# First attention's recurrence: prefix scans on VectorE against products with decay matrices on TensorE

### Which function is being tuned?

```python
def _wkv(k, v, time_decay, time_first):      # 16 heads of 64 channels
    ew = exp(-exp(time_decay)); u = time_first
    def step(carry, kv):                     # one token
        sa, sb = carry
        eu = exp(u + kt)
        num = sa + eu * vt
        den = sb + maximum(eu.sum(-1, keepdims=True), 1e-06)
        ek = exp(kt)
        new_sa = ew * sa + ek * vt
        new_sb = ew * sb + ek.sum(-1, keepdims=True)
        return (new_sa, new_sb), num / den
    ...
def _L0_attn_a_ref(x, ...):
    x_prev = x shifted by one token
    k = (x * mix_k + x_prev * (1 - mix_k)) @ Wk.T      # v likewise
    r = sigmoid((x * mix_r + x_prev * (1 - mix_r)) @ Wr.T)
    return r * _wkv(k, v, time_decay, time_first) @ Wo.T

x = x + _L0_attn_a_ref(_layernorm(x), ...)
x = x + _L0_ffn_ref(_layernorm(x), w1, b1, w2, b2)     # ternary weights
x = x + _L0_attn_b_ref(_layernorm(x), ...)
x = x + _L0_ffn_ref(_layernorm(x), w1, b1, w2, b2)
```

### Which lines change?

In a step the operands of the k, v and r projections change places, so that the tokens lie on the partitions (two chunks of 128). Each head has a decay matrix `dm` (128 x 128, with the current token's weight on its diagonal) and a matrix `em` from one chunk to the next; the weighted values and the key sums of a head, 64 columns and one, are multiplied by them on TensorE, and a state of 16 rows (`st`, spread to a block-diagonal form `sbd` by GpSimd) carries what lies before the step. VectorE divides by the 65th column and applies the gate; the gated chunk is transposed on TensorE and evacuated by ScalarE or VectorE for the output projection, which runs per chunk. The loop orders of all engines change with this. Every second ternary half goes to VectorE instead of 3 of 8 (the last eight stay with ScalarE), the staging area has three slots instead of four, and GpSimd's loads of x follow each tile's store. In DRAM the first ternary matrix lies tile by tile, so that a partition's part of a tile is one run of 8 KB instead of four of 2 KB.

```diff
+    t = np.arange(128)
+    lag = t[None, :] - 1 - t[:, None]
...
+        "c_later": (lag >= 0).astype(bfdt),
+        "c_lags": np.concatenate([np.maximum(lag, 0), lag + 128], axis=1).astype(np.float32),
+        "c_left": np.stack([255 - t, 127 - t], axis=1).astype(np.float32),
+        "c_past": np.broadcast_to(np.arange(256), (16, 256)).astype(np.float32),
+        "c_own": np.eye(16).astype(np.float32),
...
-    d["w1_t"] = A(inp["L0_ffn_w1"].T.astype(f))
+    w1 = inp["L0_ffn_w1"].T.astype(f).reshape(2, 4, 128, 8, 512)
+    d["w1_t"] = A(w1.transpose(3, 0, 2, 1, 4)).reshape(2048, 2048)
...
+         ("p65", [128, 2 * 1040], BF16), ("dm", [128, 2048], BF16), ("em", [128, 2048], BF16), ("pw", [16, 256], BF16),
+         ("st", [16, 1040], F32), ("sbd", [16, 1040], BF16), ("wq", [128, 1024], F32), ("tg", [128, 2048], BF16),
+         ("gT", [128, 1024], BF16), ("low", [128, 1024], FP8), ("stage", [128, 3072], F32),
+         ("onesw", [128, 128], F32), ("mixc", [128, 24], F32), ("ax", [128, 40], F32), ("wacc", [128, 32], F32),
+         ("hd", [128, 128], F32), ("left", [128, 32], BF16), ("hs", [16, 24], F32)]
...
-A_STEP_0 = (("k", 0, 0), ("k", 0, 1), ("k", 0, 2), ("k", 0, 3), ("v", 0, 0), ("v", 0, 1), ("r", 0, 0),
-            ("r", 0, 1), ("v", 0, 2), ("r", 0, 2), ("v", 0, 3), ("r", 0, 3))
-A_STEP = (("k", 0), ("k", 1), ("k", 2), ("k", 3), ("v", 0), ("o", 0), ("o", 1), ("o", 2), ("o", 3), ("r", 0),
-          ("v", 1), ("r", 1), ("v", 2), ("r", 2), ("v", 3), ("r", 3))
+A_STEP_0 = (("k", 0, 0), ("k", 0, 1), ("k", 0, 2), ("k", 0, 3), ("v", 0, 0), ("v", 0, 1), ("v", 0, 2), ("v", 0, 3),
+            ("r", 0, 0), ("r", 0, 1), ("r", 0, 2), ("r", 0, 3), ("t", 0, 0), ("o", 0, 0), ("o", 0, 1))
+A_STEP = (("k", 0), ("k", 1), ("k", 2), ("k", 3), ("t", -1), ("v", 0), ("v", 1), ("o", -2), ("o", -1),
+          ("r", 0), ("r", 1), ("v", 2), ("v", 3), ("r", 2), ("r", 3), ("t", 0), ("o", 0), ("o", 1))
...
-    w1v = dr["w1_t"].rearrange("(a p) o -> p a o", p=128)
+    w1v = dr["w1_t"].rearrange("(n p) (a o) -> p n a o", p=128, a=1)
...
-        return i >= 56 or i % 8 not in (0, 2, 5)
+        return i >= 56 or i % 2 == 1
...
+        def exchange(t):
+            if t < 12:
+                store(t)
+            if t < 10:
+                k = t % 6
+                e.wait_ge(S["d_r%d" % k], 16 * (t // 6 + 1))
+                e.dma_start(out=xa(t + 6), in_=xv_[:, t + 6, :]).then_inc(S["d_y%d" % k], 16)
+        def guard(n):
+            o = 32 + 16 * (n % 2)
+            e.wait_ge(S["v_z"], n + 1)
+            if n >= 2:
+                e.wait_ge(S["v_nq"], 3 * n - 3)
+            e.tensor_tensor(out=hd[:, o:o + 16], in0=hd[:, o + 64:o + 80], in1=neu,
+                            op=Alu.mult).then_inc(S["g_cz"], 1)
+            e.wait_ge(S["g_cz"], 2 * n + 1)
+            e.tensor_scalar(out=hd[:, o:o + 16], in0=hd[:, o:o + 16], scalar1=2e-6, scalar2=0.0, op0=Alu.add,
+                            op1=Alu.max).then_inc(S["g_cz"], 1)
+        a_root(e, 2)
+        a_root(e, 3)
         for gg in range(8):
+            guard(2 * gg)
+            guard(2 * gg + 1)
+            if gg == 1:
+                exchange(0)
+            if gg:
+                exchange(2 * gg - 1)
+            if gg < 6:
+                a_root(e, 2 * gg + 4)
+                a_root(e, 2 * gg + 5)
+            if gg:
+                exchange(2 * gg)
             if gg < 7:
-                a_root(e, 2 * gg + 2)
-                a_root(e, 2 * gg + 3)
-            if gg:
-                for t in (2 * gg - 2, 2 * gg - 1) if gg < 7 else ():
-                    store(t)
-                for t in (2 * gg + 4, 2 * gg + 5):
-                    k = t % 6
-                    if t < NCH:
-                        e.wait_ge(S["d_r%d" % k], 16 * (t // 6))
-                        e.dma_start(out=xa(t), in_=xv_[:, t, :]).then_inc(S["d_y%d" % k], 16)
+                e.wait_ge(S["v_as"], 3 * gg + 3)
+                e.wait_ge(S["p_an"], 6 * gg + 6)
+                e.tensor_tensor(out=heads(g["sbd"][:], 65), in0=heads(st[:], 65),
+                                in1=hs[:, 8:24].unsqueeze(2).to_broadcast([16, 16, 65]),
+                                op=Alu.mult).then_inc(S["g_sb"], 1)
...
         def proj(m, gg, j):
...
+            for ic in range(NIC):
+                o = 256 * ic + 128 * (j // 2)
+                i = e.matmul(a_bank(m, gg, j), xm[:, o:o + 128], proj_rhs(wi, ic, j % 2), start=(ic == 0),
+                             stop=(ic == NIC - 1))
+            i.then_inc(S[sem], 1)
...
-                for ic in range(NIC):
-                    o = 8192 * wi + 1024 * ic + 256 * j + 128 * half
-                    i = e.matmul(bank[:, 256 * half:256 * half + 256], W[:, o:o + 128],
-                                 xm[:, 256 * ic:256 * ic + 256], start=(ic == 0), stop=(ic == NIC - 1))
...
+        def numerators(gg, ci):
+            if ci == 0 and gg:
+                e.wait_ge(S["g_sb"], gg)
+            e.wait_ge(S["v_p"], 4 * gg + 2 * ci + 2)
+            if gg == 0 and ci == 0:
+                e.wait_ge(S["v_cst"], 4)
+            for j, (h0, h1) in enumerate(NDH):
+                n = pb[3 + j][:, 0:65 * (h1 - h0)]
+                if ci == 0:
+                    e.wait_ge(S["v_nq"], 6 * gg)
+                    if j and gg < 7:
+                        e.wait_ge(S["a_axt"], 2 * gg + 2 + j)
+                    if j == 0 and gg in (3, 4):
+                        e.wait_ge(S["v_wscale"], 2 * gg - 4)
+                elif gg < 7:
+                    e.wait_ge(S["v_as"], 3 * gg + j + 1)
+                else:
+                    e.wait_ge(S["v_nq"], 6 * gg + j + 1)
+                if gg:
+                    e.matmul(n, g["pw"][:, 128 * ci:128 * ci + 128], g["sbd"][:, 65 * h0:65 * h1], start=True,
+                             stop=False)
+                for h in range(h0, h1):
+                    nb = pb[3 + j][:, 65 * (h - h0):65 * (h - h0) + 65]
+                    if ci:
+                        e.matmul(nb, em[:, 128 * h:128 * h + 128], p65(0)[:, 65 * h:65 * h + 65], start=(gg == 0),
+                                 stop=False)
+                    m = e.matmul(nb, dm[:, 128 * h:128 * h + 128], p65(ci)[:, 65 * h:65 * h + 65],
+                                 start=(gg == 0 and ci == 0), stop=(gg == 0 or h == h1 - 1))
+                m.then_inc(S["p_an"], 1)
+        def states(gg):
+            e.wait_ge(S["v_p"], 4 * gg + 4)
+            for j, (h0, h1) in enumerate(NDH):
+                e.wait_ge(S["v_nq"], 6 * gg + j + 1)
+                for ci in range(2):
+                    m = e.matmul(pb[3 + j][0:16, 0:65 * (h1 - h0)], g["left"][:, 16 * ci:16 * ci + 16],
+                                 p65(ci)[:, 65 * h0:65 * h1], start=(ci == 0), stop=(ci == 1))
+                m.then_inc(S["p_as"], 1)
+        def g_transposes(t):
+            e.wait_ge(S["v_g"], t + 1)
+            a_bank_free(e, "t", t, 0)
+            for i in range(8):
+                o = 1024 * (t % 2) + 128 * i
+                m = e.transpose(a_bank("t", t, 0)[:, 128 * i:128 * i + 128], tg[:, o:o + 128], ident[:])
+            m.then_inc(S["p_tt"], 1)
...
+            if gg:
+                g_transposes(2 * gg - 1)
+            if gg < 7:
+                x_transposes(2 * gg + 2)
+                x_transposes(2 * gg + 3)
             if gg == 0:
                 e.wait_ge(S["d_wv"], 16)
             e.wait_ge(S["v_mv"], gg + 1)
             proj("v", gg, 0)
...
+            proj("v", gg, 1)
             if gg:
...
                 output(2 * gg - 1)
+                if gg in (3, 4):
+                    wsum(gg - 3)
                 e.wait_ge(S["v_mr"], gg + 1)
                 proj("r", gg, 0)
+                proj("r", gg, 1)
+                numerators(gg, 0)
+                proj("v", gg, 2)
+                proj("v", gg, 3)
             else:
...
+                proj("v", gg, 2)
+                proj("v", gg, 3)
+                numerators(gg, 0)
                 e.wait_ge(S["d_wr"], 16)
                 e.wait_ge(S["v_mr"], 1)
                 proj("r", gg, 0)
...
+                proj("r", gg, 1)
+            proj("r", gg, 2)
+            proj("r", gg, 3)
+            g_transposes(2 * gg)
+            if gg < 7:
+                states(gg)
+            if gg == 0:
+                numerators(0, 1)
+                e.wait_ge(S["d_wo"], 16)
+            output(2 * gg)
+            if gg:
+                numerators(gg, 1)
+        g_transposes(15)
         output(15)
...
+        def g_evac(t):
+            e.wait_ge(S["p_tt"], t + 1)
+            e.wait_ge(S["p_wo"], 2 * t)
+            e.activation(gT[:], a_bank("t", t, 0), Act.Identity, bias=0.0, scale=1.0).then_inc(S["a_gt"], 1)
...
+        e.activation(nlam, tdf[:, 0:16], Act.Exp)
+        e.activation(eu, tdf[:, 16:32], Act.Exp)
+        e.activation(hs[:, 2:3], hs[:, 0:1], Act.Exp).then_inc(S["a_dec"], 1)
+        e.wait_ge(S["v_cst"], 2)
+        for h in range(16):
```

(222 more changed lines are left out.)

214 lines of the change are left out of this document (52 added, 162 removed).

### What did one profiled run look like?

How to read it: one execution, slowest core, us unless ns; L and a number is a source line. 1 busy time by engine, 2 the same in 40 slices (tenths; PEclk the granted TensorE clock), 3 DMA queues, 4 the chain that set the end, 5 groups by cost and what they waited for, 6 DMA issues and landing times.

```text
span 1669.0 us, 27935 instructions; the slowest of 8 cores (1648.1 to 1669.0 us)
## 1 busy us (share of the span) xinstructions
PE 1506.5 (90%) x9237; PEld 826.5 (50%) x9268; DVE 1182.1 (71%) x2113; ACT 957.8 (57%) x1304; POOL 242.0 (14%) x272
## 2 busy tenths in 40 slices
PE   2788878876999999999998899989799999999999
PEld 2565556553344444444456566656444444444444
DVE  3676789987768777878755566655767777777774
ACT  4588878777655555555536444444346464646453
POOL 1010000001112121212101111101211212121210
PEclk9898888777899999999999999999899999999999
DMA  9999686564155555553355665554633434343423
GB/s 175 237 285 316 227 259 199 181 220 152 32 114 108 120 108 120 108 121 82 72 138 104 127 127 127 127 127 113 161 88 70 101 70 102 70 101 70 101 39 101
DMA packets 292718, 221.28 MB, mean 133 GB/s; under 512 B 240464, under 2 KB 240720, under 8 KB 292576
## 3 DMA queue, kind: packets, MB, share of 16 engines
q1 hardware_dynamic: 280352, 190.65, 44.5%
q0 software_dynamic: 12224, 28.84, 8.6%
HBM read 147.09 MB, written 31.46 MB: 107 GB/s over the span
## 4 chain that ended last, share of the span: by engine, by line
PE 69%; DVE 8%; ACT 8%; DMA 7%; issue 6%; SPq 0%; POOL 0%; DVEq 0%; ACTq 0%; POOLq 0%
PE pb L724 25%; PE pb L745 18%; PE pb L798 6%; PE pbf L745 6%; PE pb L667 2%; DMA w<-w_t 2%; DMA warena<-wr_t 2%; PE pbf L838 2%; PE pb L838 2%; PE pb L822 2%; PE pbf L854 1%; ACT w L970 1%; DMA kf<-kfT 1%; PE pb L854 1%; ACT kfT L1159 1%
## 5 line engine op out<-in xcount | busy, mean ns | idle before, releaser
L724 PE MATMUL pb<-w,xqT 128*128 128x512 fp8e4 x2048 | 454.1, 383 | 7.4 <-DVE hbuf L1482 4.9
L745 PE MATMUL pb<-w,hqT 128*128 128x512 fp8e4 x1504 | 408.6, 382 | 0.0
L724 PEld LDWEIGHTS pb<-w,xqT 128*128 128x128 bf16 x2048 | 199.7, 98 | 259.2 <-issue 41.1
L1104 ACT ACTIVATE hbuf<-hbuf 128x1024 f32<-128x1024 f32 x128 | 135.2, 1056 | 296.6 <-DVE hbuf L1482 292.6
L745 PEld LDWEIGHTS pb<-w,hqT 128*128 128x128 bf16 x1504 | 147.7, 98 | 180.0 <-issue 9.8
L745 PE MATMUL pbf<-w,hqT 128*128 128x512 fp8e4 x480 | 182.1, 379 | 0.0
L1098 ACT ACTIVATE hq<-hq,cst 128x1024 bf16<-128x1024 f16 x128 | 136.5, 1137 | 65.6 <-DVE hq L1515 65.6
L1109 ACT ACTIVATE sqjunk<-hbuf 128x1024 fp8e4<-128x1024 f32 x128 | 135.3, 1057 | 11.7
L1482 DVE SCALAR_TENSOR_TENSOR hbuf<-pb,fx,b1r 128x512 f32<-128x512 f32 x128 | 94.2, 747 | 60.2 <-PE pb L724 57.6
L1482 DVE SCALAR_TENSOR_TENSOR hbuf<-pb,warena 128x512 f32<-128x512 f32 x128 | 94.0, 747 | 52.2 <-PE pb L724 49.4
L798 PE MATMUL pb<-xnT,warena 128*128 128x256 bf16 x1024 | 120.2, 278 | 2.7 <-DVE am L1586 2.6
(11 more groups left out here) (235 smaller groups left out, 2312.2 us busy)
## 6 DMA issues: line engine op xcount, KB each, us to landing
w<-w_t SPq DMA_DIRECT2D x32, 1024.0 KB, 18.7
xt<-r_hbm SPq DMA_DIRECT2D x52, 512.0 KB, 4.7
w<-w_t SPq DMA_DIRECT2D x30, 512.0 KB, 9.0
stage<-w_t SPq DMA_DIRECT2D x28, 512.0 KB, 7.5
r_hbm<-xt SPq DMA_DIRECT2D x24, 512.0 KB, 3.2
y<-xt SPq DMA_DIRECT2D x15, 512.0 KB, 3.2
r_hbm<-xt POOLq DMA_DIRECT2D x8, 512.0 KB, 7.1
xt<-x POOLq DMA_DIRECT2D x8, 512.0 KB, 10.2
```

The lines of the kernel that those rows point to most:

```text
L724: m = e.matmul(pb[cb % 4][:], xqT[n % 2][:, 128 * ic:128 * ic + 128], W8[:, 4096 * cb + 512 * ic:4096 * cb + 512 * ic + 512], start=(ic == ...
L745: m = e.matmul(m2_bank(n, oh), hqT[:, 128 * hc:128 * hc + 128], W8[:, o:o + 512], start=(hc == 0), stop=(hc == 31))
L1104: e.activation(hj, hj, Act.Gelu).then_inc(S["a_gl"], 1)
```

### What were the times without the change?

| | before |
|---|---|
| measured time | 1659.78 us, median of 3 runs (1659.59 to 1661.71) |
| profiled execution, slowest core | span 1669.0 us |
| TensorE busy, matmul | 1506.5 us (90%) |
| VectorE busy | 1182.1 us (71%) |
| ScalarE busy | 957.8 us (57%) |
| GpSimd busy | 242.0 us (14%) |
| shares of the chain that ended last | PE 69%, DVE 8%, ACT 8%, DMA 7%, issue 6% |

### What did the forecast say?

The prediction took VectorE to bound steps 4 to 7 of the first attention, ScalarE and DMA steps 1 to 3. Savings of 16 us and 4 us, about 20 in all, gave 1640 us, range 1616 to 1662.

### Did it help?

Change in run time: +0.65%.

The changed kernel takes 1673.34 us (median of 7 runs) where the kernel before takes 1660.05 us in the same comparison: the ratio is 1.0065, 95% interval 1.0047 to 1.0083, so it is about 11 us slower. In two of the seven runs half of the cores ran at a lower granted clock and took about 100 us longer; the ratio leaves them out, and the median of the other five is 1671.29 us. The profiled execution has a span of 1670.2 us on its slowest core.

A forecast was written before the change was run, and what follows sets the result against it.

The forecast's parts named there:

- VectorE sets the pace of the second half: First attention, steps 4 to 7: VectorE works about 44 us of a 48.2 us step and so sets the pace.
- the scans' work goes off it: First attention: scans, 44.6 us, and the combinations behind them, 28.2 us, leave VectorE, 9.1 us a step.
- a gain for VectorE of 5 us in each of the first steps and 2 to 4 us in each of the later ones: First attention: VectorE keeps about 5 us a step in the first half, 2 to 4 in the second.
- from less work on VectorE to shorter steps: First attention: the work taken off VectorE shortens steps 4 to 7 by 16 us and steps 1 to 3 by 4 us.
- about 4 us off each of steps 4 to 7: Second half of the first attention: each step shortens by about 4 us, 16 us together.
- 1 to 2 us off each of steps 1 to 3: First half of the first attention, held by ScalarE and DMA: each step shortens by 1 to 2 us, 4 us together.
- two key sums and an evacuation: Work added to VectorE in each step of the first attention, at most 1.28 us each.
- seven more ternary halves: Work moved from ScalarE to VectorE: about 2 us each, or 3.5 us in each of steps 4 to 7.
- The start pays a little: Start of the first attention: building the decay matrices costs a little; longer runs in DRAM return it.
- The named way to the other side, 1672 us: First attention: short products and the carried state's loop stretch every step by 1 to 2 us, giving 1672 us; slower 0.16.
- 48 short products a step: TensorE: 65-column products about take back the projections' savings; in the slower case, their weight loads help stretch every step.
- the longer loop of the carried state: Slower case: a longer loop through TensorE, VectorE and GpSimd helps stretch every step by 1 to 2 us.

### Why was the prediction wrong?

1. **That VectorE sets the pace of the second half, and that the scans' work goes off it, is borne out, though no run took work off VectorE alone.** VectorE's busy time fell by 40 us (1182.1 to 1142.0). The prediction stated a gain for VectorE of 5 us in each of the first steps and 2 to 4 us in each of the later ones, 28 to 36 us. With the waits of point 2 taken away the kernel takes 1623.16 us, ratio 0.979 (0.9767 to 0.9814): without them the change is worth more than the 20 us forecast.

2. **The step that failed is the next one, from less work on VectorE to shorter steps.** The prediction took about 4 us off each of steps 4 to 7 and 1 to 2 us off each of steps 1 to 3. The 4 us do not follow from its own terms: 9.1 us off VectorE, less two key sums and an evacuation of at most 1.28 us each and less 3.5 us of ternary halves, leaves 1.8 us a step and a sum of about 11 us, not 20. But a smaller gain is not what was measured. The steps shortened by 7.9, 0.8, -3.9 and 0.3 us, and by 1.8, -7.2 and 4.7 us. The sum counted busy time and no order and no buffers, and the change rearranged both. The main cause of the slower kernel is three waits that came with the change, which the prediction put at nothing; each was shown by taking it away alone:
   - A tile of x is loaded right behind the store of the tile in the same buffer, in one queue of GpSimd, and its statistics are needed in the same step. VectorE waited 23.1 us for such loads, 12.5 at the longest. With the first two loads freed from the stores, the interval from the third to the fourth k product fell from 51.5 to 40.8 us and the ratio to the kernel before from 1.0065 to 0.998.
   - The gates of each step's first chunk are evacuated from PSUM by ScalarE, behind ternary halves in its order. TensorE's output projection waited 36.3 us for it. With VectorE doing it the ratio was 0.996.
   - Every second ternary half instead of 3 of 8 is VectorE's, with three staging slots instead of four, and ScalarE waited 36.2 us for the next halves to land where it had waited 9.4. With the old share alone it waited 11.4 us, the interval from the seventh to the eighth k product fell from 54.2 to 44.7 us, and the ratio to 0.9991.

   Together the three are worth 2.75%, about 46 us; the rest of the change gains about 35 us, of which the new DRAM layout, on the kernel before, gave 3 us. What the missing fourth staging slot costs by itself was not tried.

3. **That seven more ternary halves cost VectorE 3.5 us in each of steps 4 to 7, and ScalarE is relieved by as much, had the size and not the effect.** The priced work is 14 us in all, and with the old share put back the intervals were 10.7 us shorter together, but 9.5 of it lay in a single one. And ScalarE did not gain: it waited 26.8 us more for halves than in the kernel before (36.2 against 9.4). Whether VectorE's own time does this, or the buffers that its halves hold until it comes to them, was not separated.

4. **"The start pays a little" was too small: 13.2 us in the first interval.** It is not the building of the matrices alone: with the three waits away and 15 of 16 heads' matrices not built, the first interval stayed at 51.4 us (49.6 with them). The first output projection now stands ahead of the second k product, and there it waited 7.4 us for its weights, which land at 76.6 to 77.9 us in the changed kernel and at 68.9 to 72.3 us in the kernel before. The new DRAM layout delays them: made alone, it put their landing 60.1 us after the issue instead of 50.8. How much of the 13.2 us this is, and how much is work that only moved into the first step, stays open.

5. **The named way to the other side, 1672 us, met the time and not the reason.** It blamed 48 short products a step and the longer loop of the carried state. The 384 products kept TensorE busy for 19.9 us in all, where the old products that spread the reciprocals took 21.3, and waited 1.3 us; neither they nor the carried state's loop had to be changed to reach 1623 us. That 1672 us lies so near the measured time is luck.

Two observations of point 2 can be set beside the Trainium skill. The two 512 KB stores ahead of the late loads landed 9.9 and 14.8 us after their issue, with the 16 DMA engines 0.91 and 0.99 busy; between 95 and 145 us SyncE's queue, with its 1 MB tiles, took 67.3% of their time and GpSimd's queue 15.0%. Two other stores of GpSimd's queue landed in 2.9 and 3.3 us with the engines at 0.44 and 0.43 (a third took 3.0 us at 0.80). The Trainium skill's page "DMA: Bandwidth & Descriptors" (section "Issuing engines are not separate DMA queues") says that DMAs started by different engines run on the same 16 DMA engines and interleave; the trace agrees. In the last step ScalarE's evacuation of 1.0 us stood behind ternary pieces, and TensorE idled 8.8 us for it. The Trainium skill's page "PSUM — Partial Sum Buffer" (section "Engine vs sequencer instructions") calls ScalarE's queue a strict FIFO; the trace agrees.

### What carries over to other kernels?

When work is taken off the engine that sets the pace, write down beside the sum, for each buffer that the new order reuses, who frees it and how long before it is needed again, and for each small instruction on the path, what stands ahead of it in its engine's order. Here a gain of about 35 us was eaten by waits of 46 us that have nothing to do with the products and scans that were exchanged. A table of the intervals between one fixed instruction of each step shows which steps gained and which lost, and taking one wait away at a time shows which of them are on the path. A load that reuses the buffer of a store pays both transfers in a row, so its result should not be needed in the same step.

### What did the runs show of the hardware?

First, a stream of products of 65 columns, each with a weight load of 128 x 128, is cheap. The timeline of the changed kernel, in step 6, at a granted clock of 1.00, that is 2.4 GHz:

```profile
365.51 0.20 PE L700 MATMUL pb<-p,em 128*128 128x65 bf16 x1
365.55 0.20 PE L702 MATMUL pb<-p,dm 128*128 128x65 bf16 x1
365.58 0.19 PE L700 MATMUL pb<-p,em 128*128 128x65 bf16 x1
365.61 0.19 PE L702 MATMUL pb<-p,dm 128*128 128x65 bf16 x1
```

Inside a run of 10 to 12 one starts every 0.03 to 0.04 us, although each lasts 0.19 to 0.20 us in the records and each weight load 98 ns. The records of neighbours overlap, so neither the mean duration of one nor the sum of two rows is the cost of many.

Second, VectorE copies 128 x 1024 of bf16 out of PSUM in 0.69 us where ScalarE needs 1.01 us:

```profile
L1102 ACT ACTIVATE gT<-pb 128x1024 bf16<-128x1024 bf16 x7 | 7.1, 1009 | 0.3 <-PE pb L720 0.3
...
L1418 DVE COPY gT<-pb 128x1024 bf16<-128x1024 bf16 x6 | 4.1, 690 | 2.9 <-PE pb L720 2.9
```

That is about half of what VectorE needs for a 1024-wide piece of the ternary matrix (1.28 us), which is why the evacuation was cheap to move.
